# A token mixer in overlapping steps, with the embedding and the residual on TensorE

## The diff under test

The embedding is made by TensorE: for each tile and each of the four values, `X` (128 tokens by 64 features, a step of 4 elements) is the stationary operand and `tok_id`, the identity times a constant, the moving one; the four products accumulate in PSUM. So `h0` comes out transposed, two tiles stacked in the two halves of the partitions. ScalarE copies it out twice: with the embedding's bias (`h0T`, for the expansion) and with the bias plus `b2` (`h0bT`, for the residual). The residual is a third matmul in the projection's accumulation, so that the norm reads PSUM. The square moves to ScalarE, the division writes `H` itself, and GpSimd has no work in the loop. `X`, `h0T`, `local`, `state` get two buffers, `h0bT` three, and the engines' orders put steps of three blocks in one turn.

```diff
-        w1T = sb("w1T", [D, E])
+        w1T = sb("w1T", [P, E])
         w2T = sb("w2T", [E, D])
         rows = sb("rows", [1, NROW])
+        b2_col = sb("b2_col", [P, 1])
         mean_w = sb("mean_w", [E, P])
...
+        b2_tok = sb("b2_tok", [P, 1])
         w2state = sb("w2state", [E, D])
         w2skip = sb("w2skip", [E, D])
         bc = sb("bc", [E, 1])
@@ -219,21 +222,19 @@
         bntmp = sb("bntmp", [E, 1])
         exp_a = sb("exp_a", [E, 1])
...
-        X = sb("X", [P, TILES, D, 4])
-        h0 = sb("h0", [P, TILES, D])
-        h0b = sb("h0b", [P, TILES, D])
-        h0T = sb("h0T", [D, BLK])
+        X = [sb(f"X{i}", [P, TILES, D, 4]) for i in range(2)]
+        h0T = [sb(f"h0T{i}", [P, HALF]) for i in range(2)]
+        h0bT = [sb(f"h0bT{i}", [P, HALF]) for i in range(3)]
         padded = sb("padded", [E, IMG, SEQ + TAPS - 1])
         conv = sb("conv", [E, IMG, SEQ])
-        local = sb("local", [E, BLK])
-        state = sb("state", [E, BLK])
-        z = sb("z", [P, TILES, D])
-        h1 = sb("h1", [P, TILES, D])
+        local = [sb(f"local{i}", [E, BLK]) for i in range(2)]
+        state = [sb(f"state{i}", [E, BLK]) for i in range(2)]
         norm = Norm(sb, "norm1")
         ps_small = core.ps("ps_small", [P, 512], scope)
+        ps_first = core.ps("ps_first", [P, HALF], scope)
         ps_T = core.ps("ps_T", [D, BLK], scope)
         ps_wide = core.ps("ps_wide", [E, BLK], scope)
-        ps_out = core.ps("ps_out", [P, TILES, D], scope)
+        ps_out = core.ps("ps_out", [P, 2, HALF], scope)
...
+        def load_x(sp, b):
+            sp.dma_start(X[b % 2][:].rearrange("p t j f -> p t (j f)"),
+                         ins["x"][:, b * TILES:(b + 1) * TILES, :]).then_inc(x_in[b % 2], 16)
+
+        LOADS = 10
         CLEARS = 5
         with nc.Block() as block:
             @block.sync
             def _(sp):
                 for dst, name in ((tokw, "tokw"), (cols, "cols"), (bmcm, "bmcm"), (taps, "taps"),
-                                  (w1T, "w1T"), (w2T, "w2T"), (rows, "rows")):
+                                  (w2T, "w2T"), (rows, "rows")):
                     sp.dma_start(dst[:], ins[name]).then_inc(weights_in, 16)
+                for i in range(2):
+                    sp.dma_start(w1T[i * D:(i + 1) * D, :], ins["w1T"]).then_inc(weights_in, 16)
+                    sp.dma_start(b2_col[i * D:(i + 1) * D, :], ins["rows"][0:1, 0:D].rearrange("o d -> d o")
+                                 ).then_inc(weights_in, 16)
+                for b in range(2):
+                    load_x(sp, b)
...
+                s.did(v.tensor_tensor(b2_tok[:], b2_col[:], tokb[:, 4:5], ALU.add))
+                dve.wait_ge(consts, 2)
+                for f in range(4):
+                    s.did(v.tensor_scalar(tok_id[:, f], ident[:], tokb[:, f:f + 1], None, ALU.mult))
+                s.settle()
...
-                load(0)
-                for n in range(2):
-                    sort_table(n)
-                for b in range(1, NBLK):
-                    sp.wait_ge(h0_ready, b)
-                    load(b)
+                for b in range(NBLK):
+                    if b + 2 < NBLK:
+                        sp.wait_ge(first_ps, b + 1)
+                        load_x(sp, b + 2)
                     for n in range(2):
                         sort_table(2 * b + n)
 
             @block.tensor
             def _(pe):
-                def features_first(b):
-
-                    pe.wait_ge(h0_ready, b + 1)
+                def first(b):
+                    pe.wait_ge(x_in[b % 2], 16 * (b // 2 + 1))
+                    if b > 0:
+                        pe.wait_ge(h0T_ready, 2 * b)
+                    for tp in range(TILES // 2):
+                        for f in range(4):
+                            for h in range(2):
+                                last = nc.tensor.matmul(ps_first[h * D:(h + 1) * D, tp * P:(tp + 1) * P],
+                                                        X[b % 2][:, 2 * tp + h, :, f], tok_id[:, f],
+                                                        start=f == 0, stop=f == 3)
+                    last.then_inc(first_ps, 1)
+
+                def expand(b):
+                    pe.wait_ge(h0T_ready, 2 * b + 1)
+                    if b > 0:
+                        pe.wait_ge(gated, b)
+                    for h in range(2):
+                        rr = slice(h * D, (h + 1) * D)
+                        last = nc.tensor.matmul(ps_wide[:, h * HALF:(h + 1) * HALF], w1T[rr, :], h0T[b % 2][rr, :],
+                                                start=True, stop=True)
+                    last.then_inc(wide_ps, 1)
+
+                def project(b):
+                    pe.wait_ge(h0T_ready, 2 * b + 2)
+                    if b > 0:
+                        pe.wait_ge(centered1, b)
+                    pe.wait_ge(local_ready, b + 1)
+                    pe.wait_ge(state_ready, b + 1)
+                    for h in range(2):
+                        for tp in range(TILES // 2):
+                            at = (h * (TILES // 2) + tp) * P
+                            to = ps_out[:, h, tp * D:(tp + 1) * D]
+                            nc.tensor.matmul(to, h0bT[b % 3][:, tp * P:(tp + 1) * P], ident[:, h * D:(h + 1) * D],
+                                             start=True, stop=False)
+                            nc.tensor.matmul(to, local[b % 2][:, at:at + P], w2skip[:], start=False, stop=False)
+                            last = nc.tensor.matmul(to, state[b % 2][:, at:at + P], w2state[:],
+                                                    start=False, stop=True)
+                    last.then_inc(out_ps, 1)
+
+                def result_features(b):
+                    pe.wait_ge(h1_ready, b + 1)
+                    if b > 0:
+                        pe.wait_ge(h1_stored, b)
                     hold(pe, core.passed)
                     for t in range(TILES):
-                        last = nc.tensor.transpose(ps_T[:, t * P:(t + 1) * P], h0[:, t, :], ident[:])
-                    last.then_inc(h0T_ps, 1)
-
-                def expand(b):
-
-                    pe.wait_ge(h0T_ready, b + 1)
-                    for c in range(2):
-                        cc = slice(c * HALF, (c + 1) * HALF)
-                        last = nc.tensor.matmul(ps_wide[:, cc], w1T[:], h0T[:, cc], start=True, stop=True)
-                    last.then_inc(wide_ps, 1)
-
-                def project(b):
-
-                    pe.wait_ge(state_ready, b + 1)
-                    for t in range(TILES):
-                        tt = slice(t * P, (t + 1) * P)
-                        nc.tensor.matmul(ps_out[:, t, :], state[:, tt], w2state[:], start=True, stop=False)
-                        last = nc.tensor.matmul(ps_out[:, t, :], local[:, tt], w2skip[:],
-                                                start=False, stop=True)
-                    last.then_inc(out_ps, 1)
-
-                def result_features(b):
-                    pe.wait_ge(h1_ready, b + 1)
-                    hold(pe, core.passed)
-                    for t in range(TILES):
-                        last = nc.tensor.transpose(ps_T[:, t * P:(t + 1) * P], h1[:, t, :], ident[:])
+                        last = nc.tensor.transpose(ps_T[:, t * P:(t + 1) * P], H[:, b * TILES + t, :], ident[:])
                     last.then_inc(h1T_ps, 1)
 
-                features_first(0)
+                first(0)
                 expand(0)
-                for b in range(0, LOOPED):
-                    features_first(b + 1)
-                    project(b)
-                    expand(b + 1)
-                    result_features(b)
-                project(NBLK - 1)
-                result_features(NBLK - 1)
+                first(1)
+                for b in range(NBLK + 2):
+                    if 0 <= b - 1 < NBLK:
+                        project(b - 1)
+                    if 0 <= b - 2 < NBLK:
+                        result_features(b - 2)
+                    if b + 1 < NBLK:
+                        expand(b + 1)
+                    if b + 2 < NBLK:
+                        first(b + 2)
 
             @block.scalar
             def _(act):
+                def features(b):
+                    act.wait_ge(first_ps, b + 1)
+                    if b >= 2:
+                        act.wait_ge(wide_ps, b - 1)
+                    nc.scalar.activation(h0T[b % 2][:], ps_first[:], ACT.Identity, bias=tokb[:, 4:5]
+                                         ).then_inc(h0T_ready, 1)
+                    if b >= 3:
+                        act.wait_ge(out_ps, b - 2)
+                    nc.scalar.activation(h0bT[b % 3][:], ps_first[:], ACT.Identity, bias=b2_tok[:, 0:1]
+                                         ).then_inc(h0T_ready, 1)
+
                 def gate(b):
-                    act.wait_ge(h0T_ps, b + 1)
-                    nc.scalar.copy(h0T[:], ps_T[:]).then_inc(h0T_ready, 1)
                     act.wait_ge(wide_ps, b + 1)
```

(169 more changed lines are left out.)

## The program it belongs to

```python
# x (128, 64, 64, 4): 128 images of 64 tokens with 64 features of 4 values each
bias = einsum('bijf,hf->bijh', geom, W) + b ; h0 = bias.mean(-1)         # _L0_tok: (128, 64, 64)
# _L0_attn, the mixer, here on h0
xc = silu(einsum('bld,ed->ble', h0, w1) + b1)                            # 64 -> 128 channels
y  = conv over the 64 tokens of an image, 5 taps, each channel by itself, padding 2
y  = y + bd ; y = y * scale + (beta - rmean * scale) ; x_local = silu(y)
h  = expA * h + x_local_t * Bm ; y_t = sum(h * Cm) + Dv * x_local_t       # scan over the tokens
out = einsum('ble,de->bld', ys, w2) + b2
...
h1 = layernorm(h0 + out)     # post-norm; then the product-key memory, a linear recurrence, 16 experts
```

## Where the time went without the edit

| what | us |
|---|---|
| median of 3 runs (4818.6 to 4825.19) | 4824.63 |
| the profiled execution: its own time | 4793.62 |
| its span | 4791.8 |
| granted TensorE clock, mean of the span | 0.987 |
| first convolution starts | 26.26 |
| last instruction of the mixer ends (248.81 + 1.22) | 250.03 |
| first matmul of the memory stage starts | 255.75 |
| VectorE busy in the mixer, for a block (147.8 from 13 to 250 us, over 8) | 18.5 |
| VectorE's embedding of a block (L445 0.73, L448 2 x 1.12, L451 1.12) | 4.1 |
| TensorE's eight transposes of a block (L364, L389) | 1.89 |
| TensorE busy: page, whole span | 4460.2 (93%) |
| VectorE busy: page, whole span | 4300.5 (90%) |

### Profiler output for the unedited kernel

The page is one execution under the profiler, slowest core; times in us unless marked ns, Lnnn a source line. Parts: engine busy times, 40 slices in busy tenths (PEclk is TensorE's granted clock), DMA queues, the critical chain, the costliest instruction groups (busy, mean ns, idle before and its releaser), DMA issues. The chain is left out here.

```text
span 4791.8 us, 61249 instructions
## 1 busy us (share of the span) xinstructions
PE 4460.2 (93%) x20423; PEld 2186.3 (46%) x20423; DVE 4300.5 (90%) x12298; ACT 4113.6 (86%) x2817; POOL 298.0 (6%) x321
## 2 busy tenths in 40 slices
PE   4549999999999999999999999999999999977798
PEld 2424444444444444444444444444444444447454
DVE  5679999999999999999999999999999999957577
ACT  2249999999999999999999999999999999976111
POOL 0000000000000000000000000000000000000011
PEclk9999999999999999999999999999999999988899
DMA  5246677666766666667766776667666766620565
GB/s 132 79 110 163 163 163 177 156 158 161 171 160 158 159 165 165 157 154 165 166 163 163 167 174 158 157 158 174 154 157 159 172 156 155 155 72 1 182 239 176
DMA packets 229823, 739.57 MB, mean 154 GB/s; under 512 B 25361, under 2 KB 59426, under 8 KB 220162
## 3 DMA queue, kind: packets, MB, share of 16 engines
q1 hardware_dynamic: 204930, 649.13, 51.5%
q0 software_dynamic: 24320, 86.00, 10.9%
q10 hardware_dynamic: 256, 0.52, 0.1%
HBM read 698.85 MB, written 70.26 MB: 161 GB/s over the span
## 5 line engine op out<-in xcount | busy, mean ns | idle before, releaser
L903 PE MATMUL acc<-weight,table 128*128 128x512 f32 x7680 | 3392.4, 595 | 22.4 <-ACT weight L988 22.4
L1032 DVE TENSOR_TENSOR weight<-tile_a,tile_b 128x2048 f32<-128x2048 f32 x960 | 2215.9, 2309 | 131.8 <-DMA tile_a<-sT_all 58.9
L903 PEld LDWEIGHTS acc<-weight,table 128*128 128x128 f32 x7680 | 1433.7, 190 | 1703.4 <-issue 1647.8
L981 ACT ACTIVATE weight<-weight 128x2048 f32<-128x2048 f32 x960 | 1824.0, 1900 | 61.6 <-DVE weight L1032 59.4
L988 ACT ACTIVATE weight<-weight 128x2048 f32<-128x2048 f32 x960 | 1822.1, 1898 | 0.0
L903 PE MATMUL acc<-moved,table 128*128 128x512 f32 x512 | 230.3, 592 | 0.2 <-ACT moved L988 0.2
L1834 DVE SCALAR_TENSOR_TENSOR gated<-ps_h,nb,gateB 128x1024 f32<-128x1024 f32 x128 | 158.5, 1279 | 79.1 <-PE ps_h L1686 67.2
L1045 DVE MATCH_REPLACE8 rest<-listed,sims 128x64 f32<-128x64 f32 x1024 | 207.6, 215 | 0.0
L1049 DVE MATCH_REPLACE8 rest<-listed,rest 128x64 f32<-128x64 f32 x1024 | 202.5, 209 | 0.0
L769 POOL DMA_DIRECT2D moved<-sT_all x128 | 107.6, 984 | 1057.8 <-DMA moved<-sT_all 1056.2
L1043 DVE MAX8 listed<-sims 128x8 f32<-128x64 f32 x1024 | 158.8, 218 | 9.2 <-PE sims L814 6.8
(11 more groups left out here) (224 smaller groups left out, 3429.0 us busy)
## 6 DMA issues: line engine op xcount, KB each, us to landing
tile_a<-sT_all SPq DMA_DIRECT2D x512, 512.0 KB, 8.5
tile_b<-sT_all SPq DMA_DIRECT2D x256, 512.0 KB, 8.5
moved<-sT_all SPq DMA_DIRECT2D x128, 512.0 KB, 7.5
moved<-sT_all POOLq DMA_DIRECT2D x128, 512.0 KB, 8.9
gateB<-gates_dram SPq DMA_DIRECT2D x64, 1024.0 KB, 5.9
sT_all<-sT SPq DMA_DIRECT2D x64, 512.0 KB, 5.7
rdenB<-rows_all SPq DMA_DIRECT2D x64, 512.0 KB, 13.0
table_sorted<-in_table SPq DMA_DIRECT2D x16, 1024.0 KB, 11.0
```

Of the source, the lines that this page charges most:

```text
L903: last = mm(acc[u % 2][:, cc], table[:, jp, i, low, :], buffer(u, d)[:, low, cc], start=c == 0, stop=c == CHUNKS - 1)
L981: a.activation(buffer(u, d)[:], buffer(u, d)[:], ACT.Prelu, alpha=STEEP).then_inc(q["bent"], 1)
L1032: v_.tensor_tensor(weight[n % RING][:], spread(tile_a[i % A_RING][:], 1, 2), tile_b[:, 2 * jp:2 * jp + 2], ALU.add).then_inc(q["sum_dve"], 1)
```

## On the chip

Run time went down by 2.2%.

| | before | after |
|---|---|---|
| median of 4 runs, us | 4821.61 (4816.11 to 4825.19) | 4713.73 (4707.34 to 4713.86) |
| span of the profiled execution | 4791.8 | 4712.0 |
| last instruction of the mixer ends | 250.03 | 153.40 |
| first matmul of the memory stage | 255.75 | 159.5 |
| from there to the end of the span | 4536.05 | 4552.5 |

The ratio is 0.9779 (95% interval 0.9764 to 0.9794): 107.9 us less. The mixer is 96.6 us shorter. The other 11 us have no place in the mixer, and the change has no instruction in the later stages; the experiments come back to them. (The profiled execution of the kernel before was itself shorter than all its timed runs.)

A forecast was written before the change was run, and what follows sets the result against it. The mixer was taken as bound by the block-to-block chain, no engine being the limit. Ending it at 140 us instead of 250 gave 4825 - 110 = 4715, with some loss in waits 4720 us, range 4703 to 4785.

The forecast's parts named there:

- no engine is the limit before, but the chain through a block: Mixer before: embedding, projection and norm chain block to block; VectorE idles 57.5 us for projections, convolutions start 27.65 us apart.
- VectorE has 12.4 us of work left and a block takes 13.4: Mixer blocks: of VectorE's 18.5 us some 12.4 remain; gaps and a short wait for the root make about 13.4.
- TensorE's 64 embedding passes take 3.9 us at the quick pace: Mixer embedding on TensorE: 64 passes of 128 columns take 3.9 us quick or 6.9 slow, priced from the recurrence.
- Its other price: Embedding passes on TensorE at 0.236 us each, a quarter of a 512-column pass's 0.945: 15.1 us for 64.
- TensorE is then busy nearly all of a block, and so has the quick pace: Mixer blocks: TensorE needs about 12 us of 13.4 at the quick pace, 22.9 at the slow; quick was expected.
- the mixer ends at 140 us: Whole mixer: first convolution near 25.5 us, two blocks 22, six more 80, last norm and copies 13; 140 instead of 250.
- 110 us come off 4825: Whole kernel: the mixer's whole gain lies on the path, as memory follows it; 4825 - 110 = 4715 us.
- the table copies still fit: DMA during the mixer: table copies, 40% share of 27 us, need 10.8 us a block and still fit.
- The way to the other side: Mixer embedding: strided weights from X prevent matmul pairs overlapping; TensorE takes 31 us a block, 4850 us total; slower, chance 0.04.

## Review

### Why the prediction was right, and where it missed

The change moves the mixer's embedding, residual and square from VectorE to TensorE and ScalarE, and puts the steps of three blocks in one turn of each engine. It was forecast to take 4720 us, and took 4713.7, against 4821.6 before. **The main cause is that the mixer's blocks no longer wait through their own projection and norm, and that each needs less of VectorE**: the mixer ended at 153.4 us instead of 250.0, and the memory stage starts only when it has ended.

| the mixer's end, us | old order of steps | overlapped |
|---|---|---|
| embedding, residual, square on VectorE | 250.0 | 187.95 |
| on TensorE and ScalarE | 211.60 | 153.40 |

The overlap alone (with its second and third buffers) is worth 62.1 us and the moved work alone 38.4; together they give 96.6, a little under their sum of 100.5. With the moved work alone VectorE had 12.3 us of work a block and still waited up to 10.7 us for each projection, so a block took 20.9 to 23.8 us. With the overlap alone VectorE's own 18.2 us a block were the limit, at 20.5.

- **That no engine is the limit before, but the chain through a block: right.** A block took 28.4 us in the steady state (the forecast had 27.65, from the first two intervals), with VectorE busy for 18.5 and waiting 7.2 us for its projection; the new order alone brought 20.5 with the same arithmetic on VectorE.
- **That VectorE has 12.4 us of work left and a block takes 13.4: right, a little high.** It had 12.07 us, and a block took 12.71 in the steady state where TensorE's clock was quick.
- **That TensorE's 64 embedding passes take 3.9 us at the quick pace: right.** They took 4.11 us, and TensorE's turn was 4.11 + 5.33 (projection) + 1.13 (expansion) + 1.04 (transposes) = 11.6 us. The forecast had the price from 32 passes of the same form in the recurrence, 1.97 us. Its other price, a quarter of a 512-column pass, would have given 15.1 us at the slow pace. With the passes in groups of eight to a half of the partitions they took 5.33 us at the same clock, so the order matters by 1.30, not by 2.
- **That TensorE is then busy nearly all of a block, and so has the quick pace: the step that missed in part.** The quick pace came, but it did not last. The granted clock fell from 1.0 to 0.5 (2.4 to 1.2 GHz) at 34.5 and 75.4 us in the midst of projections, for 10 us each, and at 113 us for the rest of the mixer, when TensorE stood idle from 109 to 114.3 us for lack of an embedding to make.
- **That the mixer ends at 140 us: it ended at 153.4, and most of the 13 us lie in the tail.** By the forecast's terms (25.5 us, two blocks in 22, five of six in 80) the last convolution starts at about 114 us and the mixer ends 26 us later. It started at 115.98, and the mixer ended 37.4 us later: the last two projections took 10.3 us each at 0.5 where others took 5.4, and ScalarE normalised the last block only after copying the transposes behind the first of the two. Extra passes for TensorE in the last two turns, whose results are not used, brought the end to 145.6, and with some behind every embedding as well it came to 143.4 us. The earlier falls cost less: the block that met the second one took 15.8 us, not 12.7. By the whole kernel's time these gains are not clear of noise (4700.8 and 4703.5 us, both 0.9765 of the kernel before, with 0.974 to 0.979 as the interval; the change itself 0.9779).
- **What brings the falls in projections stays open.** In the changed kernel they struck the two projections that TensorE began after waiting 1.65 and 1.20 us, and spared those after 0.97 us or no wait; with the embedding's passes slower (5.33 us) and no wait ahead there was none. But with extra passes behind every embedding the first projection lost the clock after a wait of 0.79 us, so the length of the wait alone does not tell. The Trainium skill (TensorE: Matmul & The Clock Gate, HAM oscillation) says that TensorE's clock is lowered again when waits keep it from being busy. The fall at 113 us agrees with it; in the other two TensorE was busy by the profile when the clock fell, and no run shows whether the short wait ahead was the reason.
- **That 110 us come off 4825: the term is 13 us too large, and the time came out close all the same, by luck.** The mixer gave 96.6 us; the other 11 of the measured 107.9 are not the change's as far as any profile shows. The later stages varied between executions: memory and recurrence took 4208.75 us in one profile of the kernel before and 4225.6 in another, 4226.0 after. Against the second profile of before the span is 99.1 us shorter, of which the start of memory gives 96.9. What makes these stages vary is open.
- **That the table copies still fit: right, with little room.** From 20 to 100 us the share of the DMA engines read 1.0 or more, against 0.40 before; the embedding never waited for its input.
- **The way to the other side, that the slow pace stays and TensorE takes 31 us a block, for 4850 us, did not come near**: the longest block with part of a projection at the slow pace took 15.8 us.

### What to carry to other kernels

Where no engine is busy more than two thirds of a block, first count the waits inside one block's chain: here, reordering the steps so that a block's projection and norm fall into the next block's convolution was worth more (62 us) than removing a third of the busiest engine's work (38 us), and the two gains nearly added up. Price small f32 matmuls from rows of the same shape and order, not from the columns of a large one. When a pipeline runs dry, look at the engine that has lost its work: here, keeping TensorE busy in the last two turns, with passes whose results are not used, let the mixer end 7.8 us sooner. Look also at what the last block still waits for behind older blocks on each engine; another order of ScalarE's steps in the tail was not tried.

### What the runs showed of the hardware that was not expected

- With a slower embedding on TensorE (5.33 instead of 4.11 us a block) the mixer was 4.7 us shorter; the granted clock then stayed at 1.0 from the second block until TensorE ran out of embeddings, at 107 us, and the block that had taken 15.8 us took 12.7.
- The clock fell while TensorE was busy by the profile: in a projection of 48 passes of 64 columns, each behind a weight load of 128 columns (0.39 us a pair, then 0.63), for 10 us at 34.5 and at 75.4 us.
- Two f32 matmuls of 64 rows and 512 columns that read different halves of the partitions took 2.08 us at the slow pace (1.13 at the quick one); on the same half they took 3.78 at the slow one.
- Where the trace has no clock record the granted clock reads 1.00: the whole mixer before stood at 1.00, and its passes have the lengths that the kernel after shows at 0.50.
